# Mixture of experts on one NeuronCore: routing, ranks, first shared expert and second biases in one stage; row indices by matrix products

**Trace summary.** One profiled execution on the slowest core, in us unless ns is written; L12 is line 12 of the kernel. 1 busy time (PEld: TensorE's weight loads), 2 busy tenths in 40 slices (PEclk: granted clock), 3 DMA queues, 4 the chain that ended last, 5 costly groups with the idle time before them and its releaser, 6 DMA issues. The chain is left out here.

```text
span 3369.9 us, 43620 instructions
## 1 busy us (share of the span) xinstructions
PE 2930.5 (87%) x14659; PEld 1876.5 (56%) x14662; DVE 1321.0 (39%) x2116; ACT 1033.6 (31%) x2384; POOL 956.8 (28%) x920
## 2 busy tenths in 40 slices
PE   7887989985499598799969899999999577999997
PEld 3463433335387255488848645555557535777772
DVE  3575246644111237544342255555543421111115
ACT  1462325541011146333310044444442101222220
POOL 1362200010310225154412055555541051221116
PEclk9999989995699789899979999999999677999998
DMA  2333433200597333244334322122110006999996
GB/s 84 76 76 128 153 65 77 57 4 27 185 322 258 104 75 76 82 140 140 134 103 150 111 105 78 63 77 77 63 53 1 29 18 221 345 341 334 335 288 198
DMA packets 309893, 442.83 MB, mean 131 GB/s; under 512 B 37310, under 2 KB 170918, under 8 KB 309768
## 3 DMA queue, kind: packets, MB, share of 16 engines
q1 hardware_dynamic: 279304, 369.85, 35.6%
q0 software_dynamic: 15488, 44.09, 4.2%
q10 hardware_dynamic: 14976, 27.27, 2.3%
HBM read 327.65 MB, written 88.17 MB: 123 GB/s over the span
## 5 line engine op out<-in xcount | busy, mean ns | idle before, releaser
L1588 PE MATMUL ps<-moe_blocks_xgt,moe_blocks_w 128*128 128x128 f32 (+1 forms) x3072 | 367.0, 278 | 8.5 <-DMA moe_blocks_b1s<-rb_cols 5.2
L1588 PEld LDWEIGHTS ps<-moe_blocks_xgt,moe_blocks_w 128*128 128x128 f32 (+1 forms) x3072 | 351.7, 185 | 17.2 <-issue 16.2
L2495 POOL TENSOR_TENSOR normed<-normed,xa_core_rinv 128x257 f32<-128x257 f32 (+1 forms) x256 | 266.1, 1062 | 274.2 <-DVE xa_core_rinv L2426 274.2
L1570 PE MATMUL ps<-moe_blocks_w,moe_blocks_ht 128*128 128x512 f32 (+1 forms) x624 | 284.9, 593 | 0.0
L2462 ACT ACTIVATE normed<-ps,xa_core_nmax 128x257 f32<-128x257 f32 (+1 forms) x256 | 173.8, 685 | 324.7 <-DVE xa_core_nmax L2421 324.3
L2421 DVE TENSOR_REDUCE xa_core_nmax<-ps 128x1 f32<-128x257 f32 (+1 forms) x256 | 164.4, 683 | 251.3 <-PE ps L2372 251.3
L2372 PE MATMUL ps<-xa_core_k,xa_core_q 128*128 128x512 f32 x512 | 243.8, 600 | 15.6 <-DVE xa_core_k L2411 12.3
L1659 DVE COPY moe_blocks_y<-ps 128x512 f32<-128x512 f32 x104 | 71.9, 692 | 462.6 <-PE ps L1570 462.6
L510 POOL TENSOR_TENSOR sa_w<-sa_w,sa_core_rinv 128x256 f32<-128x256 f32 (+3 forms) x128 | 159.5, 1254 | 242.0 <-DVE sa_core_rinv L457 241.6
L2398 PE MATMUL ps<-xa_core_pt,xa_core_v 128*128 128x512 f32 x512 | 225.1, 592 | 0.7 <-DVE xa_core_pt L2434 0.7
L723 DVE TENSOR_REDUCE xa_nmax<-ps 128x1 f32<-128x1024 f32 x128 | 153.3, 1215 | 90.8 <-PE ps L714 90.3
(11 more groups left out here) (295 smaller groups left out, 5414.2 us busy)
## 6 DMA issues: line engine op xcount, KB each, us to landing
moe_blocks_w<-L_ffn_rw SPq DMA_DIRECT2D x80, 704.0 KB, 6.2
moe_blocks_w<-L_ffn_rw SPq DMA_DIRECT2D x80, 512.0 KB, 7.1
moe_blocks_w<-L_ffn_w SPq DMA_DIRECT2D x24, 1408.0 KB, 7.5
moe_y<-moe_blocks_y ACTq DMA_DIRECT2D x104, 256.0 KB, 6.4
sa_packed<-sa_parts SPq DMA_DIRECT2D x192, 128.0 KB, 2.4
k_raw<-xa_kq_raw SPq DMA_DIRECT2D x64, 256.0 KB, 2.0
v_rows<-normed SPq DMA_DIRECT2D x64, 256.0 KB, 2.3
xa_core_k<-k_raw SPq DMA_DIRECT2D x32, 512.0 KB, 4.5
```

What stands on the lines that cost most here:

```text
L1570: mm = nc.tensor.matmul(g.ps[:, 6 + s % 2, :], ht[0:fn, s % 2, f, :], w2s[s][0:fn, f, :], start=(f == 0), stop=(f == NF - 1))
L1588: mm = nc.tensor.matmul(g.ps[0:fn, 2 + s % 2 + 2 * half, f * P:(f + 1) * P], w1s[s][:, k, half * F + f0:half * F + f0 + fn], xgt[:, s % 2, ...
L2495: ins = nc.gpsimd.tensor_tensor(prob[:, n % PR, lo:hi], prob[:, n % PR, lo:hi], rinv[:, n % PR, m:m + 1].to_broadcast([P, hi - lo]), ALU.mult)
```

**Starting point.**

| | before |
|---|---|
| time, median of 3 runs | 3354.45 us (3352.89 to 3355.01) |
| the profiled execution's own time | 3372.02 us |
| its span in the profile | 3369.9 us |
| mean granted TensorE clock, share of full speed | 0.924 |
| PE, DVE, ACT, POOL busy | 87%, 39%, 31%, 28% |

**Computes.**

```python
def _expert_apply(xf, w1, b1, w2, b2):
    return jnp.maximum(xf @ w1 + b1, 0.0) @ w2 + b2
flat = x.reshape(-1, d)                       # 1024 x 512, normalised
shared_out = sum of _expert_apply over 2 shared experts, / 2     # hidden size 352
probs = jax.nn.softmax(flat @ router_w + router_b, axis=-1)      # 32 experts
topk_p, topk_i = jax.lax.top_k(probs, 6)
topk_p = topk_p / jnp.sum(topk_p, axis=-1, keepdims=True)
gates = zeros.at[arange(T)[:, None], topk_i].add(topk_p)
routed_out = sum over e of gates[:, e] * _expert_apply(flat, w1[e], b1[e], w2[e], b2[e])
return shared_out + routed_out
```

**Change tried.** The router, the placing, the first shared expert and the second biases become one stage, `route`. Its router weights and tables are loaded in the norm, its shared weights at its start. The hidden units of the shared expert follow the logits on TensorE; the ranks are products of 16-bit ones and zeros. GpSimd sums the gates. The second biases and the shared expert's own are one product with 33 rows, and the shared outputs are added to the residual once. In place of the table in DRAM, for each choice VectorE writes two selection tables (which row of a block, and token number in the column of its block), and TensorE multiplies them and accumulates over choices and tiles: the sum is the index of tokens by row and block. The number of a block's expert is found with blocks over partitions and turned. The blocks and the closing stage stay as they are, but for the constant that the closing stage now sets itself.

```diff
@@ -106,7 +106,7 @@
         rstd_done, normed, turned, copied = st.sem("rstd_done"), st.sem("normed"), st.sem("turned"), st.sem("copied")
         rows_stored = st.sem("rows_stored")
         with nc.Block() as block:
-            if prefetch is not None:
+            if prefetch is not None and rows_dram is None:
                 @block.sync
                 def _(sp):
                     prefetch(sp)
@@ -114,6 +114,7 @@
             if rows_dram is not None:
                 @block.sync
                 def _(sp):
+                    prefetch(sp)
                     for half in range(2):
                         a, b = half * NT // 2, (half + 1) * NT // 2
                         sp.wait_ge(normed, b)
@@ -1171,48 +1172,187 @@
-def router(nc, g, st, wr, bias, experts, top_k, gates, iota_e, pick, best):
...
+class RouteLoads:
...
+    def load(self, sp):
+        a = self.a
+        sp.dma_start(self.w[:, :, :], self.wr.rearrange("(k p) e -> p k e", p=P)).then_inc(self.loaded, 16)
+        if self.bias is not None:
+            sp.dma_start(self.bs[:, :], self.bias.partition_broadcast(P)).then_inc(self.loaded, 16)
+        sp.dma_start(self.iota[:, :], a["iota"].partition_broadcast(P)).then_inc(self.tables_loaded, 16)
+        sp.dma_start(self.ids[:, :], a["ids"]).then_inc(self.tables_loaded, 16)
+        sp.dma_start(self.earlier[:, :], a["earlier"]).then_inc(self.tables_loaded, 16)
+    def load_shared(self, sp, e):
+        a = self.a
+        sp.dma_start(self.w1[:, :, :], a["L1_ffn_sw1"][e].rearrange("(k p) f -> p k f", p=P)).then_inc(self.w1_loaded, 16)
+        sp.dma_start(self.b1[:, :], a["sb1_cols"][e]).then_inc(self.w1_loaded, 16)
+        sp.dma_start(self.b2[0:self.experts, :], self.b2_rows).then_inc(self.w2_loaded, 16)
+        sp.dma_start(self.b2[self.experts:self.experts + 1, :], a["L1_ffn_sb2"][e:e + 1, :]).then_inc(self.w2_loaded, 16)
+        sp.dma_start(self.w2[:, 0:2, :], a["L1_ffn_sw2"][e, 0:256, :].rearrange("(c p) n -> p c n", p=P)
+                     ).then_inc(self.w2_loaded, 16)
+        sp.dma_start(self.w2[0:FCH[2][1], 2, :], a["L1_ffn_sw2"][e, 256:F, :]).then_inc(self.w2_loaded, 16)
+def route(nc, g, st, r, experts, top_k, best, places, block_row, index, blocks):
...
+    spots, owner = st.sbuf("spots", [P, 2, NT, P], F32R), st.sbuf("owner", [P, 2, NT, blocks])
+    tokens = st.sbuf("tokens", [P, 2, NT, blocks], F32R)
...
+    with nc.Block() as blk:
+        if r.shared:
+            @blk.sync
+            def _(sp):
+                r.load_shared(sp, 0)
+        @blk.tensor
         def _(pe):
-            pe.wait_ge(loaded, 32 if bias is None else 48)
+            def hidden(u):
+                half, f = divmod(u, NF)
+                f0, fn = FCH[f]
+                if u >= 4:
+                    pe.wait_ge(h_done, u - 3)
+                for k in range(KC):
+                    mm = nc.tensor.matmul(g.ps[0:fn, 4 + u % 4, :], r.w1[:, k, f0:f0 + fn],
+                                          g.xt[:, k, half * 512:(half + 1) * 512], start=(k == 0), stop=(k == KC - 1))
+                mm.then_inc(h_made, 1)
+            def outputs(t):
+                if t >= 4:
+                    pe.wait_ge(y_added, t - 3)
+                nc.tensor.matmul(g.ps[:, 4 + t % 4, :], gt[:, t * P:(t + 1) * P], r.b2[:, :], start=True, stop=False)
+                for f, (f0, fn) in enumerate(FCH):
+                    mm = nc.tensor.matmul(g.ps[:, 4 + t % 4, :], ht[0:fn, f, t * P:(t + 1) * P], r.w2[0:fn, f, :],
+                                          start=False, stop=(f == NF - 1))
+                mm.then_inc(y_made, 1)
+            pe.wait_ge(r.loaded, 16 if r.bias is None else 32)
             for t in range(NT):
                 for k in range(KC):
-                    mm = nc.tensor.matmul(g.ps[:, 0, t * experts:(t + 1) * experts], g.xt[:, k, t * P:(t + 1) * P],
-                                          w[:, k, :], start=(k == 0), stop=(k == KC - 1))
+                    mm = nc.tensor.matmul(g.ps[:, 0, t * E:(t + 1) * E], g.xt[:, k, t * P:(t + 1) * P], r.w[:, k, :],
+                                          start=(k == 0), stop=(k == KC - 1))
             mm.then_inc(made, 1)
-        @block.scalar
+            if r.shared:
+                pe.wait_ge(r.w1_loaded, 32)
+                for u in range(2 * NF):
+                    hidden(u)
+            pe.wait_ge(tables, 2)
+            pe.wait_ge(counted, 1)
+            for t in range(NT):
+                for j in range(t + 1):
+                    nc.tensor.matmul(g.ps[:, 1, t * E:(t + 1) * E], earlier16[:, :] if j == t else ones16[:, :],
+                                     mine[:, j, :], start=(j == 0), stop=(j == t))
+            for j in range(NT):
+                mm = nc.tensor.matmul(g.ps[:, 2, 0:E], ones16[:, :], mine[:, j, :], start=(j == 0), stop=(j == NT - 1))
+            mm.then_inc(ranked, 1)
+            if r.shared:
+                pe.wait_ge(gated, 2 * top_k - 1)
+                for t in range(NT):
+                    mm = nc.tensor.transpose(g.ps[0:E, 3 * (t // HALF), t % HALF * P:(t % HALF + 1) * P], gates[:, t, :],
+                                             g.ident[:, :])
+                mm.then_inc(gates_turned, 1)
+                pe.wait_ge(r.w2_loaded, 64)
+                pe.wait_ge(h_done, 2 * NF)
+                pe.wait_ge(ones_put, 1)
+                pe.wait_ge(gt_done, 2)
+                for t in range(HALF):
+                    outputs(t)
+            for k in range(top_k):
+                pe.wait_ge(spots_done, k + 1)
+                pe.wait_ge(tokens_done, k + 1)
+                for t in range(NT):
+                    mm = nc.tensor.matmul(g.ps[:, 0, 0:blocks], spots[:, k % 2, t, :], tokens[:, k % 2, t, :],
+                                          start=(k == 0 and t == 0), stop=(k == top_k - 1 and t == NT - 1))
+                mm.then_inc(indexed, 1)
+            pe.wait_ge(row_done, 1)
+            nc.tensor.transpose(g.ps[0:1, 2, 0:blocks], row[:, :], g.ident[0:blocks, 0:blocks]).then_inc(row_turned, 1)
+            if r.shared:
+                for t in range(HALF, NT):
+                    outputs(t)
+        @blk.scalar
         def _(act):
             act.wait_ge(step, 3)
             nc.scalar.activation(logit[:, :, :], logit[:, :, :], ACT.Exp).then_inc(exped, 1)
-        @block.vector
+            if r.shared:
+                act.wait_ge(r.w1_loaded, 32)
+                for u in range(2 * NF):
+                    half, f = divmod(u, NF)
+                    f0, fn = FCH[f]
+                    act.wait_ge(h_made, u + 1)
+                    nc.scalar.activation(ht[0:fn, f, half * 512:(half + 1) * 512], g.ps[0:fn, 4 + u % 4, :], ACT.Relu,
+                                         bias=r.b1[0:fn, f:f + 1]).then_inc(h_done, 1)
+                act.wait_ge(gates_turned, 1)
+                for half in range(2):
+                    nc.scalar.activation(gt[0:E, half * 512:(half + 1) * 512], g.ps[0:E, 3 * half, :], ACT.Copy,
+                                         scale=float(NSH)).then_inc(gt_done, 1)
+        if r.shared:
+            @blk.gpsimd
+            def _(pool):
+                nc.gpsimd.memset(gt[E:E + 1, :], 1.0).then_inc(ones_put, 1)
+                pool.wait_ge(ones_put, 1)
+                pool.wait_ge(picked, 1)
+                for k in range(top_k):
+                    if k:
+                        pool.wait_ge(gated, 2 * k - 1)
+                    ins = nc.gpsimd.tensor_tensor(gates[:, :, :] if k == 0 else part[:, :, :], pick[:, k],
+                                                  best[:, :, k:k + 1].to_broadcast(shape), ALU.mult)
+                    ins.then_inc(gated, 1)
+                    if k:
+                        pool.wait_ge(gated, 2 * k)
+                        nc.gpsimd.tensor_tensor(gates[:, :, :], gates[:, :, :], part[:, :, :], ALU.add).then_inc(gated, 1)
+        @blk.vector
...
+            dve.wait_ge(r.tables_loaded, 48)
+            nc.vector.tensor_copy(earlier16[:, :], r.earlier[:, :]).then_inc(tables, 1)
+            nc.vector.memset(ones16[:, :], 1.0).then_inc(tables, 1)
+            if r.shared:
+                nc.vector.memset(share[:, :], 1.0 / NSH).then_inc(tables, 1)
+            then(nc.vector.tensor_scalar(limits[:, :], r.iota[:, 0:NT], float(P), None, ALU.mult))
...
+            for k in range(top_k):
+                then(nc.vector.tensor_tensor(pick[:, k],
+                                             r.iota[:, 0:E].rearrange("p (o e) -> p o e", o=1).to_broadcast(shape),
+                                             atf[:, :, k:k + 1].to_broadcast(shape), ALU.is_equal))
+            with nc.allow_low_precision(reason="sums of zeros and a single one are exact"):
+                nc.vector.tensor_reduce(mine[:, :, :], pick[:, :, :, :].rearrange("p k t e -> p t e k"), X_AXIS,
+                                        ALU.add).then_inc(counted, 1)
...
```

(219 more changed lines are left out.)

33 lines of the change are left out of this document (8 added, 25 removed).

**Effect.** New time over old: 0.9635, so faster.

The changed kernel takes 3236.12 us (median of 4 runs, 3230.90 to 3237.17); before, beside it, 3354.73 us. The ratio is 0.9635 (95% interval 0.9621 to 0.9648): 118.6 us less. The forecast was 3240.

A forecast was written before the change was run, and what follows sets the result against it. No engine is full; the chain of short stages through each mixture sets the time. Saving 72 us in the second mixture and 42 in the first, 114 together, gives 3354 - 114 = 3240 us, between 3220 and 3264.

The forecast's parts named there:

- 96 in place of 168 us: Second mixture, from normalised rows ready to index ready: the summed steps take 96 us in place of 168, 72 less.
- Logits 20 us: Second mixture, norm to logits: 20 us in place of 24, since the loads move into the norm.
- Hidden units 23.7: Second mixture, shared expert's hidden units on TensorE after the logits: 23.7 us, with VectorE's choosing hidden beneath them.
- Gates turned 3: Second mixture, turning the gates after the rank products: 3 us.
- Rank products "a third": Second mixture, rank products in 16 bits: a third of the 18.87 us wait, 6 us; first mixture 7 for ranks.
- Index products 13 us: Second mixture: 13 us, an estimate, paced by VectorE writing two selection tables per choice with only two buffers.
- Outputs 15 and 15 us: Second mixture, shared outputs: four tokens' tiles at 3.83 us before the index products, 15 us, and the last four, 15.
- First mixture 48 us in place of 90: First mixture, norm to index: 20 logits, 7 choosing, 7 ranks, 5 placing, 8 index products, some barrier; 42 us less.
- The way to be slower that the forecast named: Both stretches: in-order TensorE queue stalls and GpSimd's gate sums hold VectorE up; about 3375 us, chance of slower 0.02.
- Every term doubled: Both stretches: the condition the prediction set for growing past their old lengths, to about 3375 us.

**Why the forecast was right, and which terms were off.**

The main cause: the kernel is 118.6 us faster because the chain from the norm to the first expert block is shorter in both mixtures, 91.3 to 41.3 us in the first and 169.2 to 98.8 in the second (from the end of the norm on VectorE to GpSimd's first copy of an index for the blocks). The experts and the closing sum run the same work in about the same time (the rest of the program after the second stretch: 562.8 us before, in a profiled execution that was 0.5% above its median, and 556.6 after).

What the parts are worth was read by undoing each alone in the changed kernel, which takes 3236.12 us. With the rank products in 32 bits again it took 3271.75 us: 17.6 us more in the first mixture and 14.5 in the second. With the scattered table put back in place of the index products it took 3278.38: 20.3 and 23.1 more. With the shared expert and the biases as stages of their own it took 3281.21: 42.7 more in the second. In the first mixture table and ranks make 37.9 of the 50.1; the other 12.2 were not undone alone. By the traces 3.0 of them are the logits, which come earlier because their weights are loaded in the norm (24.33 to 21.35 us after the norm), and 4.0 are the barrier and the load at the start of the separate placing stage (VectorE waited 0.95 and 3.08 us there), which is gone.

In the second mixture the three parts add up to 80.3, more than the 70.4 gained, because the products and the merging lean on each other. A fourth run, with both undone (3296.76 us), completes the square:

| second mixture, norm to blocks (us) | separate stages | merged |
|---|---|---|
| table in DRAM | 134.5 | 122.0 |
| products | 141.5 | 98.8 |

While the shared expert was a stage of about 60 us with an idle GpSimd, it covered the scatters, which take 60.4 us one after another. In the kernel before, the first and the last scatter and the last shared output were:

```profile
2720.30 1.04 POOL L1725 DMA_INDIRECT moe_table<-moe_ids,moe_places  x1 [40.96 <-POOLq L67]
...
2779.76 0.96 POOL L1725 DMA_INDIRECT moe_table<-moe_ids,moe_places  x1 [0.30 <-issue]
```

```profile
2778.37 0.75 DVE L1334 SCALAR_TENSOR_TENSOR residual<-ps,moe_share,residual 128x512 f32<-128x512 f32 x1 [3.08 <-PE ps L1314]
```

So with separate stages the products lose 7.0 us against the table. Merging alone gains 12.6, since the scatters then reach past the shared outputs. Together they gain 35.7. Each cell is one trace, and the same stretch can differ by some 2 us between traces. The other 34.6 of the way from 169.2 to 134.5 are the 16-bit ranks (the wait for the counts falls from 18.87 to 0.50 us when nothing stands before them), the logits (24.13 to 19.75 us after the norm), and 11.9 of gate sums moved to GpSimd, block search over partitions and a stage less, which were not taken apart.

The forecast was 3240 us: it named this chain, from the norm to the index and in the second mixture on to the last shared output, and added up its steps. For the second mixture it came to 96 in place of 168 us; measured to the last shared output it is 97.1. Its terms, by the trace:

- Logits 20 us: 20.04. Hidden units 23.7: 22.5. Gates turned 3: 2.3 (2623.10 to 2625.38).
- Rank products "a third" of the 18.87 us that VectorE waited for them before, 6 us: 1.2. The third had no row behind it. This is the term that failed in size, and it does so in both mixtures: the forecast allowed 7 for it in the first, where VectorE waits 0.51.
- Index products 13 us: 14.2 (2641.86 to 2656.08). VectorE's tables set the pace, as foreseen, for four of the six choices; the first two tables were written beneath the outputs.
- Outputs 15 and 15 us, four tiles each: 16.5 and 18.8. In each four the first tile was slow, 5.5 and 7.2 us in place of 3.83, at a granted clock of 0.69 and 0.51 (below).
- Not in the sum: 1.3 us to turn the blocks' numbers and 0.8 for the last addition.
- First mixture 48 us in place of 90: 39.8 to the index (785.08 to 824.83). Of the 8 missed, 6.5 are the ranks and 2.2 the index products (5.8, not 8); the logits, 21.35 and not 20, took 1.3 back.

So the forecast of 114 less was short by 4.6 us. That the second mixture came out within 1.1 us is luck in part: 6.7 us too much for hidden units, ranks and gates stood against 6.5 too little for products and outputs and 2.1 left out. The first mixture's errors did not cancel. The way to be slower that the forecast named, one in-order TensorE queue that stalls while GpSimd's gate sums hold VectorE up, came about only in small: between index products TensorE waited 5.3 us for tables and VectorE 5.6 for TensorE, and the gate sums were done at 2622.31, before the ranks. (Every term doubled, as the forecast put it, would give 30 us more than before, about 3384 and not 3375.)

What stays open: the blocks need the index and the numbers of their experts, which are there 77 us after the norm, but they wait for the end of the stage, 20 us of shared outputs later. No run tried to let them start earlier.

**What to carry to other kernels.**

Before replacing a slow step, ask what covers it: the scatters were nearly free beside a 60 us stage, and became the longest thing left once that stage was merged. Changes that are weak or harmful alone can be worth the most together (here 7.0 us lost by one and 12.6 gained by the other, but 35.7 by both), so undo them singly and in pairs. Masks of ones and zeros should go to the matrix engine in 16 bits, which hold 0 and 1 exactly: 44 small products fell from 19 us to 1.2.

**What the runs showed of the hardware.**

Small 32-bit products cost far more than their columns. With the ranks put back to 32 bits, the second mixture's ran at both clocks in one go, and the granted clock fell while they ran, with TensorE busy all the time. (The rows are start and end, length, busy us of PE, PEld, DVE, ACT and POOL with the number of instructions, granted clock as a share of 2.4 GHz, DMA share, GB/s.)

```profile
2639.60:2645.00 5.40, 5.40 (x51) 5.40 (x50) 0.00 (x0) 0.68 (x1) 0.00 (x0) 1.00 0.00 0
2645.90:2653.20 7.30, 7.30 (x36) 7.30 (x37) 0.00 (x0) 0.00 (x0) 0.00 (x0) 0.50 0.01 2
```

Two records make one product of 32 columns: 0.21 us each at 2.4 GHz (5.40 over 25.5), 0.41 at 1.2 GHz (7.30 over 18). The hidden units' 32-bit products in the changed kernel, with 16 times the columns, take 0.94 us each (22.5 over 24, granted clock 0.93). In 16 bits the changed kernel's 44 products of 32 columns take 1.25 us in all at 2.4 GHz, from 2622.00 to 2623.25, and start 25 ns apart (the last group 0.90 us after the first, 36 products on):

```profile
2622.00 0.18 PE L1292 MATMUL ps<-moe_route_mine,moe_route_earlier 128*128 128x32 bf16 x1
2622.03 0.18 PE L1292 MATMUL ps<-moe_route_mine,moe_route_ones 128*128 128x32 bf16 x1
...
2622.90 0.35 PE L1295 MATMUL ps<-moe_route_mine,moe_route_ones 128*128 128x32 bf16 x8
```

The Trainium skill, "TensorE: Matmul & The Clock Gate" (section "Wait — 56ns, not 53.3ns?"), says that matmuls start no closer than about 25 ns however few their columns are; the trace agrees with its 25 ns. At 1.2 GHz the first mixture's 44, of 8 columns, take 1.31 us and start 27 ns apart.

During the index products, small ones with gaps (9.2 us busy in 14.5), the granted clock fell from 1.00 (until 2647.2) to 0.50 (from 2648.9), and the large products behind them paid. The stretches of the index products, of the tile of outputs after them and of the three tiles after that:

```profile
2641.90:2656.40 14.50, 9.23 (x51) 8.19 (x49) 11.48 (x17) 0.00 (x0) 0.00 (x0) 0.69 0.00 1
2657.40:2664.60 7.20, 7.20 (x8) 2.34 (x8) 1.93 (x3) 0.00 (x0) 0.00 (x0) 0.51 0.00 0
2664.70:2676.20 11.50, 11.50 (x25) 4.01 (x24) 2.25 (x3) 0.00 (x0) 0.00 (x0) 1.00 0.00 0
```

The first tile took 7.2 us, nearly all of it at 1.2 GHz, the others 3.83 each at 2.4. The first tile of the four before the index products shows the same in small: the transposes of the gates ran at 1.00, then TensorE waited 1.25 us, and the tile took 5.5 us at a mean of 0.69.
